# Selective scan: where VectorE waits for the next broadcast row of B

**Trace summary.** How to read it: one execution, slowest core, us unless ns; L and a number is a source line. 1 busy time by engine, 2 the same in 40 slices (tenths; PEclk the granted TensorE clock), 3 DMA queues, 4 the chain that set the end, 5 groups by cost and what they waited for, 6 DMA issues and landing times. The chain is left out here.

```text
span 2633.6 us, 49155 instructions
## 1 busy us (share of the span) xinstructions
PE 2300.1 (87%) x17037; PEld 1610.8 (61%) x17037; DVE 1953.8 (74%) x4315; ACT 1513.2 (57%) x3369; POOL 1331.4 (51%) x1271
## 2 busy tenths in 40 slices
PE   5859898989898997879999978988986999899797
PEld 2545566555656565567777755655653777777555
DVE  5999999999999999256667646777776555566535
ACT  6667778778787875332333324544554666655522
POOL 2787868696868686243323223444565232331411
PEclk7859898999899997989999988999997999898899
DMA  6444443434344444020000134234302000000300
GB/s 199 150 134 149 133 148 128 153 128 153 128 151 136 142 136 132 9 77 1 1 1 1 25 71 77 53 64 69 66 3 75 16 18 22 18 21 15 113 15 9
DMA packets 139463, 206.76 MB, mean 79 GB/s; under 512 B 24481, under 2 KB 59426, under 8 KB 139090
## 3 DMA queue, kind: packets, MB, share of 16 engines
q1 hardware_dynamic: 137234, 200.73, 26.3%
q0 software_dynamic: 960, 2.62, 0.3%
q10 hardware_dynamic: 1024, 0.26, 0.1%
HBM read 161.29 MB, written 14.68 MB: 67 GB/s over the span
## 5 line engine op out<-in xcount | busy, mean ns | idle before, releaser
L427 POOL TENSOR_TENSOR ma_seen<-ma_state,ma_cs 128x1024 f32<-128x1024 f32 x256 | 603.3, 2361 | 265.4 <-DVE ma_state L1069 254.9
L1069 DVE TENSOR_TENSOR_SCAN ma_state<-ma_decay,ma_last,ma_drive 128x512 f32<-128x512 f32 x512 | 650.6, 1271 | 0.0
L1056 DVE TENSOR_TENSOR ma_drive<-ma_weight,ma_bs 128x512 f32<-128x512 f32 x512 | 357.3, 698 | 37.5 <-ACT ma_weight L903 5.6
L647 PEld LDWEIGHTS ma_acc<-ident,ma_seen 128*128 128x128 f32 x2048 | 256.0, 152 | 147.3 <-POOL ma_seen L427 82.2
L647 PE MATMUL ma_acc<-ident,ma_seen 128*128 128x128 f32 x2048 | 290.1, 292 | 57.4 <-POOL ma_seen L427 57.2
L916 ACT ACTIVATE ma_decay<-ma_dt,ma_a_neg 128x512 f32<-128x512 f32 x512 | 338.5, 710 | 0.7 <-DVE ma_dt L1132 0.6
L2197 DVE CUSTOM_DVE_ANT_0 sw_score<-sw_score,both_band 128x256 f32<-128x256 f32 (+1 forms) x512 | 197.3, 447 | 53.1 <-PE sw_score L2011 41.9
L2135 ACT ACTIVATE sw_prob<-sw_turned 128x512 f32<-128x512 f32 (+1 forms) x256 | 135.5, 581 | 175.1 <-PE sw_turned L2025 150.0
L104 POOL TENSOR_TENSOR moe_h_low<-both_V,light_wqkv 128x512 fp32r<-128x512 f32 x80 | 104.8, 1310 | 247.5 <-DVE light_wqkv L100 240.0
L1933 POOL TENSOR_SCALAR_AFFINE_SELECT sw_prob<-sw_prob 128x512 f32<-128x512 f32 x128 | 84.1, 657 | 209.8 <-ACT sw_prob L2135 209.8
L1657 DVE TENSOR_TENSOR both_V<-both_V,moe_up 128x512 f32<-128x512 f32 x80 | 55.0, 687 | 120.6 <-PE moe_up L1446 75.3
(11 more groups left out here) (591 smaller groups left out, 5745.9 us busy)
## 6 DMA issues: line engine op xcount, KB each, us to landing
ma_bs<-bc_rows SPq DMA_DIRECT2D x256, 256.0 KB, 3.3
ma_cs<-bc_rows SPq DMA_DIRECT2D x256, 256.0 KB, 3.2
ma_h<-kept_taps SPq DMA_DIRECT2D x28, 256.0 KB, 4.3
both_wide<-both_kh SPq DMA_DIRECT2D x28, 192.0 KB, 4.5
both_wide<-both_qh SPq DMA_DIRECT2D x20, 256.0 KB, 4.9
x_rows<-X SPq DMA_DIRECT2D x1, 4096.0 KB, 14.2
light_rows<-li_y SPq DMA_DIRECT2D x32, 128.0 KB, 1.7
out_dram<-li_o SPq DMA_DIRECT2D x32, 128.0 KB, 1.8
```

What stands on the lines that cost most here:

```text
L427: g.tensor_tensor(out=seen[n % RR][:, :, :], in0=state[n % SR][:, :, :], in1=each(cs[n % CR][:, :], 2), op=ALU.mult).then_inc(S["seen_full ...
L647: ins = t.matmul(accs(j, mm), seen[n % RR][:, mm, j * P:(j + 1) * P], K["ident"][:, :], is_transpose=True, start=False, stop=(last_ and j ...
L1056: v.tensor_tensor(out=drive[mm][:, :], in0=weight[mm][:, :], in1=bs[n % CR][:, :], op=ALU.mult).then_inc(S["drive_done"], 1)
L1069: v.tensor_tensor_scan(state[n % SR][:, mm, :], decay[s % DR][:, :], drive[mm][:, :], last[:, k, m:m + 1], ALU.mult, ALU.add).then_inc(S[" ...
```

**Timings so far.**

| what | value |
|---|---|
| time, median of 3 runs | 2637.77 us (2637.44 to 2639.56) |
| profiled execution, its time | 2635.35 us |
| profiled execution, its span | 2633.6 us |
| TensorE clock granted, mean | 0.924 of full speed |
| VectorE busy, 60 to 1060 us | 963.07 us |
| TensorE busy, 60 to 1060 us | 863.78 us |
| GpSimd busy, 60 to 1060 us | 770.00 us |
| ScalarE busy, 60 to 1060 us | 747.16 us |
| drives on VectorE | 512, from 44.0 to 1061.8 us |
| broadcast of a row of B, 256 KB | 3.3 us from issue to landing (median) |

**Computes.**

```python
def step(s, inp):
    d, u_i, b_i, c_i = inp
    s = s * jnp.exp(d[..., None] * A) + (d * u_i)[..., None] * b_i[:, None, :]
    y = jnp.einsum('bdn,bn->bd', s, c_i)
    return (s, y)
...
_, ys = lax.scan(step, s0, inputs)
```

**Patch.** VectorE's wait for the row of B of step n + 1 is taken out of the drive that reads it (block 0 of step n + 1) and put in front of the first scan of step n, one scan earlier in the program: the order there is now drive (n, 1), wait for B of n + 1, scan (n, 0), drive (n + 1, 0), scan (n, 1). The wait for the first row stands ahead of the first drive. The values and counts waited for are the same.

```diff
+            def bs_came(n):
+
+                dve.wait_ge(b_in[n % CR], 16 * (n // CR + 1))
+
             def drives(s):
 
                 n, mm = divmod(s, 2)
                 i, q = divmod(n, Q)
                 h = q // NS
-                if mm == 0:
-                    dve.wait_ge(b_in[n % CR], 16 * (n // CR + 1))
                 if q % NS == 0:
                     dve.wait_ge(S["w_moved"], 2 * (2 * i + h) + mm + 1)
                 since(dve, "scan_done", s - 1)
...
                         if s + 1 < 2 * Q * GROUPS:
                             drives(s + 1)
+                        if mm == 0 and Q * i + q + 1 < Q * GROUPS:
+                            bs_came(Q * i + q + 1)
                         scans(s)
...
             first_dt(1)
+            bs_came(0)
             drives(0)
```

**Estimate beforehand.** VectorE was taken to set the pace in the first phase, with short gaps between its own instructions. Saving 0.07 us at some 202 drives gives 14 us, hence 2624 us, range 2620 to 2633 us.

**Effect.** The edit hardly moved the run time (-0.48%).

With the wait moved the kernel takes 2627.9 us (median of 21 runs) and the kernel before 2639.9 us (median of 21 runs). The ratio is 0.9952, with a 95% interval of 0.993 to 0.9973, so it is faster by 7 to 18 us. The interval is wide because both kernels' times fall into two groups (over the whole range 2635.99 to 2660.02 us and 2622.58 to 2651.87 us). With the change 16 runs took 2622.6 to 2631.0 us at a mean granted clock of 0.922 to 0.927, and five took 2642.7 to 2651.9 us at 0.910 to 0.918. Before it 14 runs took 2636.0 to 2643.9 us and seven 2652.6 to 2660.0 us. Group against group the medians differ by 11.0 us (2638.7 to 2627.7) and 11.2 us (2655.5 to 2644.3). The two profiled executions, at the same mean granted clock of 0.924, have spans of 2633.6 and 2625.5 us.

The account below looks back on a forecast made before the run.

Parts of the forecast that it names:

- the size and the place: Even drives: a second wait beside the one for the scan costs 0.07 us each, 14 us in all.
- 202 drives: Of 256 steps, without the first, about 38 where a gate or statistic hides the wait, about 15 keeping the weights' wait.
- free in front of the scan: Before even scans: one more satisfied wait passes under the running drive; scans start 0.60 us behind their drive despite two to four waits.
- all of it should reach the end: From the first phase's drives to the kernel's end: phases run one behind another, so the whole 14 us shortens the time.
- The wait for B one scan earlier: Before the first scan: B's row, issued at 414.33 us, lands in about 3.3 us; its scan comes at about 422 us.

**Why the prediction was right, and where it was not.**

**The main cause.** The kernel went from 2639.9 to 2627.9 us. The gain comes from what stands between a scan and the next even drive (block 0 of a step). The drive's wait for that scan used to be held by a separate wait instruction ahead of it, because the wait for B was written first and was carried by the drive itself. With the wait for B gone, the drive carries the wait for the scan, and starts 1.30 us behind the scan's start and not 1.38. Over all drives, idle time before them that is not put down to ScalarE fell from 31.9 to 17.1 us. With only the order of the waits swapped and nothing moved, the distance also became 1.30 us, this idle time 15.5 us, and the way from the first drive to the last 6.3 us shorter (1017.8 to 1011.5 us). With the wait for B put back at the drive, although satisfied by then, the distance was 1.38 us again, the idle time 31.7 us and the way 1020.4 us.

**Right: the size and the place.** The forecast read 0.07 us off the difference of even and odd distances (1.38 against 1.31 us), and off an odd drive with a second wait for something other than B (1.37 us), and took it for the price of a second wait in front of an instruction that waits for the scan. Times 202 drives this was 14 us; the trace of the change has 14.8 us. With ScalarE's copies taken out of the way in both kernels, idle time before the drives fell by 14.9 us when the wait was moved. The wording was too wide: the second wait as such is free if the wait for the scan is the one that the instruction carries. The forecast did not ask which of the two waits the drive carries, and that is the mechanism.

**Right: it is free in front of the scan.** The forecast let the moved wait pass under the drive that runs ahead of the scan. The scan starts 0.61 us behind its drive with four waits, with five, and even with nine (four separate wait instructions).

**Missed: "all of it should reach the end".** The forecast put nothing against other engines becoming the limit. In the traces 8.7 us were left of the way. A faster VectorE comes to ScalarE's work earlier: its waits for the copy of new weights rose from 5.6 to 10.1 us, and waits for decays from 0 to 1.3 us. ScalarE itself is held there; its timeline in the changed kernel, with idle time and releaser in brackets:

```profile
418.84 0.69 ACT L879 ACTIVATE ma_h<-ma_bank,ma_b_fc 128x512 f32<-128x512 f32 x1 [2.21 <-PE ma_bank L616]
419.43 0.28 ACT L894 ACTIVATE ma_last<-ma_state,ma_goes_on 128x2 f32<-128x2 f32 x1
419.61 1.32 ACT L916 ACTIVATE ma_decay<-ma_dt,ma_a_neg 128x512 f32<-128x512 f32 x2
420.84 0.28 ACT L894 ACTIVATE ma_last<-ma_state,ma_goes_on 128x2 f32<-128x2 f32 x1
421.03 1.10 ACT L903 ACTIVATE ma_weight<-ma_wdt 128x512 f32<-128x512 f32 x2
```

It stood idle 2.21 us for TensorE's hidden layer (line 616), and only then came, in program order, to the decays and the copies; the drive started at 421.64, once the first copy was made. That giving back goes with VectorE's speed: with the late wait separate at every drive, which makes the way 14.8 us longer than before, the waits for the copies were 0.9 us; in two kernels with it separate at the even drives 5.6 and 8.0 us; in three with it carried 10.1, 12.4 and 14.4 us. The spread within these groups, some 2 to 4 us, is as large as part of the effect, so the 8.7 us come from one execution for each kernel and are not an exact share. And it isn't bound to the copies: with them out of the way and the wait moved, 3.5 us of waits for decays and 1.2 us more for TensorE stood there instead. Placing ScalarE's copies earlier, or giving the weights a second buffer, was not tried.

**The time.** The forecast was 2624 us, the median is 2627.9. The medians of all runs differ by 12.0 us, those of the runs in the same group by 11.0 and 11.2, the profiled executions by 8.1. The interval of the ratio (7 to 18 us) holds both 8.7 and 14 us. So part of the 14 us did not reach the end, but whether it was 3 or 5 us stays open; the forecast lies 3.9 us below the median, well inside its range, also because the kernel before took 2639.9 us over 21 runs and not the 2637.77 us it started from.

**The wait for B one scan earlier.** The forecast had the row of B landed by then, and it was: no idle time before scans is put down to a DMA.

**Carried and separate waits.** The next instruction starts 1.30 us behind the scan's start where it carries the late wait, 1.38 us where a separate instruction does, and a scan starts 0.61 us behind its drive where the separate waits are satisfied early. The Trainium skill, page "Perfetto Trace Analysis" (section "DVE / Act Engine Instruction (TENSOR_ADD, Activation, etc)"), has an instruction pushed with its wait into a queue of its own while the sequencer goes on to the next one. For an instruction that the sequencer handles alone (section "Sequencer-only Instruction (DRAIN, etc)" of the same page) the next is decoded only once its wait is over. The three distances are in keeping with it; what the 0.07 us consist of no trace here shows.

**What to carry to other kernels.**

Where an instruction of the engine that sets the pace has several waits, the one that ends last should be carried by the instruction itself; in this compiler's output that is the wait written first. It is worth looking which wait stands where, since reordering the lines alone brought the same 0.07 us at each of some 200 places that moving the wait did, and among the runs at a high clock the same time (2626.44 us against 2627.74). Satisfied waits cost nothing in front of an instruction that is itself queued behind a running one: up to four separate wait instructions passed under a drive of 0.70 us. Where times fall into groups by granted clock, compare group with group: over all its runs the median of the kernel with only the order swapped showed no gain at all. And a saving on the engine that sets the pace is worth its sum only until the next engine binds: here, in the traces, over a third of it, 14 less 8.7 us, went mostly into waits for ScalarE.

**What else the runs showed.**

A wait for the instruction just before may cost something even if it is carried. The gate, which needs nothing of the scan ahead of it, starts 1.18 us behind the scan's start in the changed kernel, inside the scan's 1.27 us, while a drive starts 1.30 us behind it:

```profile
431.88 1.27 DVE L1071 TENSOR_TENSOR_SCAN ma_state<-ma_decay,ma_last,ma_drive 128x512 f32<-128x512 f32 x1
433.06 1.20 DVE L1079 TENSOR_TENSOR ma_gz<-ma_acc,ma_gz 128x1024 f32<-128x1024 f32 x1
```

The Trainium skill, page "VectorE: DVE Perf Modes", section "The DRAIN you can't avoid", has a chain of eight copies that takes as long with a semaphore after each as with one after the last only. Here the carried wait goes with 0.12 us more, and for this kernel the measurement decides. But gate and drive are different instructions, and no run took a drive's wait alone away, so the cost is not shown.

In the changed kernel with the first drives of a half reading their weights where GpSimd wrote them, the 30 drives that read from SBUF took 699 to 1970 ns, 879 in the median; those that read weights from PSUM took 670 to 700 ns. One that took 1.90 us ran while GpSimd multiplied (SBUF and PSUM are two memories; GpSimd's copy of the weights lies in SBUF, ScalarE's in PSUM). From the timeline of the changed kernel with these drives:

```profile
425.74 5.12 POOL L427 TENSOR_TENSOR ma_seen<-ma_state,ma_cs 128x1024 f32<-128x1024 f32 x2
...
426.75 1.90 DVE L1061 TENSOR_TENSOR ma_drive<-ma_wdt,ma_bs 128x512 f32<-128x512 f32 x1
```

GpSimd's own products took 2.56 us each there, not 2.36. The same page of the Trainium skill (section "Two Vector instructions with no wait between them") says that a VectorE instruction with two SBUF tensors reads the second through an interface shared with GpSimd; this trace is in keeping with it, but no run here took GpSimd's work away to show it.
